# A four-layer graph network: the third layer's edge filter made in the second layer's softmax stage and kept in DRAM

**Profile.** The page is one execution under the profiler, slowest core; times in us unless marked ns, Lnnn a source line. Parts: engine busy times, 40 slices in busy tenths (PEclk is TensorE's granted clock), DMA queues, the critical chain, the costliest instruction groups (busy, mean ns, idle before and its releaser), DMA issues.

```text
span 1089.0 us, 13422 instructions
## 1 busy us (share of the span) xinstructions
PE 926.4 (85%) x5072; PEld 724.6 (67%) x5072; DVE 714.2 (66%) x1444; ACT 433.8 (40%) x770; POOL 189.6 (17%) x136
## 2 busy tenths in 40 slices
PE   6363466899984999999999959999999999999995
PEld 3223466688863666667676745888888888888862
DVE  8579886577776888787878864555554455545333
ACT  2400000344441767676676721333333333343321
POOL 0000000344460436354554200000000000000000
PEclk9775677799996999999999988999999999999998
DMA  7400000000000000000000220000000000030000
GB/s 268 193 3 28 1 2 2 14 1 1 1 2 2 2 4 2 4 2 4 3 4 7 110 68 18 12 20 10 10 10 10 11 13 17 10 126 1 1 1 20
DMA packets 7767, 27.69 MB, mean 25 GB/s; under 512 B 1534, under 2 KB 2066, under 8 KB 6422
## 3 DMA queue, kind: packets, MB, share of 16 engines
q1 hardware_dynamic: 7702, 26.83, 6.9%
HBM read 26.30 MB, written 0.52 MB: 25 GB/s over the span
## 4 chain that ended last, share of the span: by engine, by line
PE 69%; DVE 23%; DMA 3%; ACT 3%; issue 2%; SPq 1%; DVEq 0%; ACTq 0%
PE PS L638 13%; PE PS L639 12%; PE PS L898 11%; PE PS L914 5%; PE PS L913 5%; PE PS L915 5%; DVE MSG L1343 3%; DMA LW<-in_idx_rows 3%; PE PS L632 2%; PE PS L708 2%; PE PS L670 2%; PE PS L900 1%; PE PS L901 1%; PE PS L715 1%; DVE WN L1111 1%
## 5 line engine op out<-in xcount | busy, mean ns | idle before, releaser
L638 PE MATMUL PS<-MSG,EN 128*128 128x512 f32 x512 | 202.3, 395 | 16.7 <-DVE MSG L1343 16.2
L639 PE MATMUL PS<-MSG,EN 128*128 128x512 f32 x512 | 199.7, 390 | 0.0
L638 PEld LDWEIGHTS PS<-MSG,EN 128*128 128x128 f32 x512 | 96.0, 188 | 45.9 <-DVE MSG L1343 23.9
L404 POOL TENSOR_SCALAR EN<-node_row,src_col 128x256 fp32r<-128x256 f32 x64 | 88.0, 1391 | 128.8 <-PE PS L639 128.8
L1443 DVE TENSOR_TENSOR HT<-U,HT 128x512 fp32r<-128x512 f32 x64 | 44.3, 693 | 99.2 <-ACT U L596 99.2
L639 PEld LDWEIGHTS PS<-MSG,EN 128*128 128x128 f32 x512 | 96.1, 188 | 19.7 <-issue 0.2
L593 ACT ACTIVATE MSG<-U 128x512 fp32r<-128x512 f32 x64 | 40.6, 634 | 156.1 <-DVE U L1448 156.1
L913 PE MATMUL PS<-W2S,HT 128*128 128x512 f32 x256 | 99.6, 389 | 0.0
L914 PE MATMUL PS<-W2S,HT 128*128 128x512 f32 x256 | 99.6, 389 | 0.0
L915 PE MATMUL PS<-W2S,HT 128*128 128x512 f32 x256 | 99.6, 389 | 0.0
L1443 DVE TENSOR_TENSOR MSG<-U,MSG 128x512 fp32r<-128x512 f32 x64 | 44.3, 693 | 82.6 <-ACT U L596 82.6
(11 more groups left out here) (276 smaller groups left out, 1887.6 us busy)
## 6 DMA issues: line engine op xcount, KB each, us to landing
LW<-in_idx_rows SPq DMA_DIRECT2D x4, 2048.0 KB, 7.2
L<-in_ea64T SPq DMA_DIRECT2D x32, 128.0 KB, 2.7
WN<-in_L_WT SPq DMA_DIRECT2D x2, 1024.0 KB, 7.5
LW<-in_L_W1ab SPq DMA_DIRECT2D x1, 2048.0 KB, 8.0
WN<-in_L_W SPq DMA_DIRECT2D x2, 1024.0 KB, 5.2
LW<-in_L_W SPq DMA_DIRECT2D x1, 2048.0 KB, 9.6
V<-in_L_b SPq DMA_DIRECT2D x3, 256.0 KB, 7.8
LW<-in_ea20T SPq DMA_DIRECT2D x16, 40.0 KB
```

The source lines that it names most:

```text
L404: last = pool.tensor_scalar(EN[:, b, j], node_row[:], src_col[:, t:t + 1], None, ALU.is_equal)
L638: pe.matmul(o, lhsT, hi, start=start, stop=False, skip_group_check=skip)
L639: return pe.matmul(o, lhsT, lo, start=False, stop=stop, skip_group_check=skip)
```

**Timings so far.**

| what | us |
|---|---|
| median of 3 runs | 1092.03 (1090.59 to 1093.16) |
| profiled execution, its own time | 1090.86 |
| its span | 1089.0 |
| TensorE matmul busy | 926.4 (85%) |
| VectorE busy | 714.2 (66%) |
| ScalarE busy | 433.8 (40%) |
| GpSimd busy | 189.6 (17%) |

**Computes.**

```python
h = relu(layernorm(x))                                    # before every layer
# first layer: normalized adjacency times a dense layer
adj[src, dst] = 1; adj[i, i] = 1
x = x + (d[:, None] * adj * d[None, :]) @ (h @ W.T + b)   # d = 1 / sqrt(row sums of adj)
# second layer: attention with 8 heads
e = leaky_relu(e_src + e_dst, 0.2) * (1 + et_emb[edge_type]) * edge_weight
e = exp(e - segment_max(e, dst)[dst])
x = x + layernorm(segment_sum(h_src * e / segment_sum(e, dst)[dst], dst) + h)
# third layer: tensor products, weighted by an edge filter; messages are gathered by dst and summed by src
hid = softplus(f_ij @ Wf1 + bf1) - log(2)                 # f_ij: 8192 x 20, hid: 8192 x 128
W = (hid @ Wf2 + bf2) * edge_weight[:, None]              # the filter: 8192 x 512 of it is needed
m = [s * W0, dot(v, Y) * W1, outer(s, Y) * W2, v * W3]    # products of node scalars, vectors and Y(r)
x = x + linear(softplus(linear(segment_sum(m, src))))
# fourth layer: two dense layers with mish on every edge, summed by dst, two more on the nodes
```

**Change tried.** The filter of the third layer is made tile by tile into a table in DRAM (64 x 128 x 512 fp32): 40 tiles among the second layer's logit chunks and radix digits, and 24 inside the third layer's own loop, one in every second of its first 48 tiles. The loop loads the filter of each tile from the table, 256 KB, into four buffers. The softplus is one table function on ScalarE, and the low part of its result is made on GpSimd. The edge ends are cast to bytes once, stored to DRAM and broadcast as bytes; a quarter of the first layer's one-hots is made on ScalarE. Logits are reduced chunk by chunk. The radix masks are laid out by column value, so that one comparison with a constant covers all 64 tiles, and the first digit, whose top bit is a sign, uses eight columns instead of sixteen.

```diff
 NB = T // QT
 PART = 32
+KP = 10
+FILTER_A = (0, 2, 5, 8, 11, 14, 17, 20, 22)
+FILTER_R = (22, 24, 26, 28, 30, 32, 34, 37, 40)
...
+        uppers = lambda k: NQ if k else NQ // 2
+        def filter_hid(g):
+            if g < KP:
+                return [EN[:, g % 2, 2 * k:2 * k + 2].rearrange("p a b -> p (a b)") for k in range(2)]
+            return [HT[:, g % 2, k, 0] for k in range(2)]
+        def filter_bank(t):
+            return bank(3 + t % 2) if t < KP * G else bank(6)
+        def filter_stage(t):
+            if t < KP * G:
+                return WN[:, t % 4], f"filter_out{t % 4}", t // 4
+            n = t - KP * G
+            return u(2304 + n % 2 * C, C), f"filter_late{n % 2}", n // 2
+        def loop_tile(t):
+            n = (t - 1) // 2
+            return KP * G + n if t > 0 and t % 2 and n < T - KP * G else None
+        def loop_group(t):
+            g = KP + (t + 4) // 8
+            return g if t % 8 == 4 and g < NG else None
...
+            sp.wait_ge(sem("idx_bytes"), 1)
+            sp.dma_start(rows8.rearrange("a (p c) -> p a c", p=P), idx_bytes[:]).then_inc(sem("rows8"), 16)
...
-            for k in range(4):
-                if k:
-                    sp.wait_ge(sem("rows_cast"), k)
-                load(sp, LW[:].rearrange("p a b -> p (a b)").bitcast(I32),
-                     row(d["idx_rows"][1 - k // 2, (k % 2) * (E // 2):(k % 2 + 1) * (E // 2)]), "rows")
...
+            def rbf(g):
+                if g >= 2:
+                    sp.wait_ge(sem("f_h_ps"), g - 1)
+                sp.dma_start(fT[:, g % 2], d["ea20T"][:, g * GE:(g + 1) * GE]).then_inc(sem(f"in_rbf{g % 2}"), 16)
+            def filter_store(t):
+                stage, name, _ = filter_stage(t)
+                sp.wait_ge(sem("f_ev"), t + 1)
+                sp.dma_start(l2_table[t], stage).then_inc(sem(name), 16)
+            sp.wait_ge(sem("rows8"), 16)
+            load(sp, dst_row[:], row(rows8[1]), "dst_row")
+            load(sp, src_row[:], row(rows8[0]), "src_row")
...
+                rbf(2)
+                rbf(3)
+                for c in range(NCH):
+                    for t in range(FILTER_A[c], FILTER_A[c + 1]):
+                        filter_store(t)
+                        if t % G == G - 1 and t // G + 4 < KP + 2:
+                            rbf(t // G + 4)
+                    if c + 2 < NCH:
+                        types(c // 2 + 1, c % 2, True)
+                for t in range(FILTER_R[0], FILTER_R[-1]):
+                    filter_store(t)
+                    if t % G == G - 1 and t // G + 4 < KP + 2:
+                        rbf(t // G + 4)
...
+                def filter_load(t):
+                    if t >= 4:
+                        sp.wait_ge(sem("l2_msg"), t - 3)
+                    else:
+                        sp.wait_ge(sem(f"filter_out{t}"), 16 * KP)
+                    if t >= KP * G:
+                        _, name, k = filter_stage(t)
+                        sp.wait_ge(sem(name), 16 * (k + 1))
+                    sp.dma_start(WN[:, t % 4], l2_table[t]).then_inc(sem(f"in_filter{t % 4}"), 16)
+                for t in range(T):
+                    filter_load(t)
+                    if t % 8 == 0 and KP + 2 + t // 8 < NG:
+                        rbf(KP + 2 + t // 8)
+                    late = loop_tile(t - 5)
+                    if late is not None:
+                        filter_store(late)
...
+            def filter_low(g):
+                hi, lo = filter_hid(g)
+                pool.wait_ge(sem("f_hi"), g + 1)
+                pool.tensor_tensor(lo, soft[g % 2], f(hi), ALU.subtract).then_inc(sem("f_lo"), 1)
+            if layers > 2:
+                pool.wait_ge(sem("f_split_hi"), 1)
+                pool.tensor_tensor(WF2[:, 1], raw_f[:, 0], f(WF2[:, 0]), ALU.subtract).then_inc(sem("f_split"), 1)
+                pool.wait_ge(sem("f_split"), 1)
+                pool.tensor_tensor(BF2[32:33], raw_f[32:33, 1], f(BF2[32:33]), ALU.subtract).then_inc(sem("f_split"), 1)
+                for g in range(KP):
+                    filter_low(g)
...
+            act.wait_ge(sem("in_idx_runs"), 16)
+            act.activation(idx_bytes[:], idx_runs, ACT.Copy).then_inc(sem("idx_bytes"), 1)
+            def sources(t0, t1):
+                fl = lambda a: a.rearrange("p a b -> p (a b)")
+                for t in range(t0, t1, G):
+                    for j in range(t, t + G):
+                        last = act.activation(fl(SN16[1][:, j:j + 1]), node_row16[:], ACT.Square,
+                                              bias=src_neg[:, T // 2 + j:T // 2 + j + 1])
+                    chain(last)
+                    act.activation(fl(SN16[1][:, t:t + G]), fl(SN16[1][:, t:t + G]), ACT.Relu, bias=1.0,
+                                   scale=-1.0).then_inc(sem("l0_sources"), 1)
             norm("n0")
+            act.wait_ge(sem("src_neg"), 1)
+            sources(0, G)
             transposed("n0", 3, hT)
+            sources(G, 3 * G)
             if layers > 2:
                 rsqrt_guess("r2", r_v, r_y)
-            for k in range(4):
-                act.wait_ge(sem("in_rows"), 16 * (k + 1))
-                rows = (dst_row, src_row)[k // 2]
-                act.activation(rows[:, (k % 2) * (E // 2):(k % 2 + 1) * (E // 2)],
-                               LW[:].rearrange("p a b -> p (a b)").bitcast(I32), ACT.Copy).then_inc(sem("rows_cast"), 1)
+            sources(3 * G, T // 2)
...
+            def filter_soft(g):
+                hi, _ = filter_hid(g)
+                act.wait_ge(sem("f_h_ps"), g + 1)
+                if g >= 2:
+                    act.wait_ge(sem("f_lo"), g - 1)
+                act.activation(soft[g % 2], bank(7), ACT.Softplus, bias=bf1[:, 0:1]).then_inc(sem("f_y"), 1)
+                act.wait_ge(sem("f_y"), g + 1)
+                if g >= 2:
+                    act.wait_ge(sem("f_w_ps"), (g - 1) * G)
+                act.activation(soft[g % 2], soft[g % 2], ACT.Identity, bias=mlog2[:, 0:1]).then_inc(sem("f_ssp"), 1)
+                act.wait_ge(sem("f_ssp"), g + 1)
+                act.activation(hi, soft[g % 2], ACT.Copy).then_inc(sem("f_hi"), 1)
+            def filter_evict(t):
+                stage, name, k = filter_stage(t)
+                act.wait_ge(sem("f_w_ps"), t + 1)
+                if k:
+                    act.wait_ge(sem(name), 16 * k)
+                act.activation(stage, filter_bank(t), ACT.Copy, scale=ew[:, t:t + 1]).then_inc(sem("f_ev"), 1)
...
+                    act.preload_act_table_set("softplus")
+                    act.wait_ge(sem("in_l2_weights"), 80)
+                    act.wait_ge(sem("in_ew"), 16)
+                    filter_soft(0)
+                    filter_soft(1)
+                    for t in range(KP * G):
+                        filter_evict(t)
+                        if t % G == G - 1 and t // G + 2 < KP:
+                            filter_soft(t // G + 2)
+                    act.preload_act_table_set("natural_log_exp_and_others")
...
-                def weights(t, q, free):
-                    act.wait_ge(sem("l2_w_ps"), t + 1)
-                    if free:
-                        act.wait_ge(sem("l2_msg"), t - 1)
-                    act.activation(l2_w[:, q].rearrange("p a b -> p (a b)"), bank(6), ACT.Copy,
-                                   scale=ew[:, bass.ds(t, 1)]).then_inc(sem("l2_w"), 1)
...
-                        if not (end and j == G - 1):
-                            weights(t + 1, (j + 1) % 2, not (start and j == 0))
                         outer(t, j % 2, not (start and j < 2))
                         high(t, j % 2, not (start and j < 2))
-                        if j == 0 and not end:
-                            filt_abs(g + 1)
-                        if j == 1 and not end:
-                            filt_ln(g + 1)
-                act.wait_ge(sem("in_l2_weights"), 80)
-                weights(0, 0, False)
+                        if loop_group(t - 1) is not None:
+                            filter_soft(loop_group(t - 1))
+                        if loop_tile(t - 1) is not None:
+                            filter_evict(loop_tile(t - 1))
...
-            for t in range(T):
+            for t in range(T // 2):
                 if t % (2 * G) == 0:
                     pe.wait_ge(sem("l0_onehots"), t // (2 * G) + 1)
-                for h in range(NH):
-                    m = pe.matmul(bank(h)[:, 0:N], EN16[:, t, h * P:(h + 1) * P], SN16[2 * t // T][:, t % (T // 2)],
-                                  start=t == 0, stop=t == T - 1)
+                if t % G == 0:
+                    pe.wait_ge(sem("l0_sources"), t // G + 1)
+                for k in range(2):
+                    for h in range(NH):
+                        m = pe.matmul(bank(h)[:, 0:N], EN16[:, t + k * (T // 2), h * P:(h + 1) * P], SN16[k][:, t],
+                                      start=t + k == 0, stop=t + k == T // 2)
...
+            def filter_hidden(g):
```

(112 more changed lines are left out.)

**Forecast.** The prediction took three places on the path that sets the end: first layer, second layer's softmax stage, third layer's loop. Terms 15 - 12 + 6 + 5 + 57 = 71 us gave 1021 us; no range, but about 1110 us if slower.

**Outcome.** The kernel now needs 5.0% less time.

The median went from 1091.31 us (1087.37 to 1093.16) to 1036.03 us (1033.94 to 1036.52). The ratio is 0.950, 95% interval 0.947 to 0.953: faster. The span of the profiled execution went from 1089.0 to 1034.7 us. TensorE is busy for as long as before (926.5 us), VectorE for 665.7 instead of 714.2, ScalarE for 448.6 instead of 433.8.

The account below looks back on a forecast made before the run.

Parts of the forecast that it names:

- The loop's floor: Third layer's loop, tiles that make no filter: VectorE's chain with latencies put at 3.25 us a tile, 3.04 of it busy.
- The price of a filter tile left in the loop: Third layer's first 48 tiles: every second makes its filter at about 3.95 us, so they average 3.65 with fp32 products.
- The gain of the third layer: Third layer: 64 tiles fall from 281 us to 227, gain 54, and 3 more at its start, 57 together.
- What the old loop hung on: Old third-layer loop, 4.39 us a tile: forty tiles lose four of sixteen TensorE matmuls; VectorE loses the split, 0.61 each.
- The logit stage: Second layer's softmax stage: 22 filter tiles between logit chunks add about 26 us of TensorE; 12 us expected lost.
- The radix stage: Second layer's radix digits: 6 us returned by cheaper masks and a higher granted clock.
- The first layer: First layer: byte copy removes the casts ahead of the root; one-hots counted by 36 to 38 us, not 53; gain 15.
- The end of the second layer: End of the second layer's softmax stage: about 5 us of filter preparation leave the path.
- The way to a slower kernel: TensorE stalls the softmax stage behind stores and evictions, loop waits for DRAM filter tiles, 1.4 us more each: about 1110.

**Why the prediction was right in direction and near in size, and where its steps missed.**

Forecast: 71 us less, 1021 us. Measured: 55 us less, 1036.0. The main cause of the gain is the third layer's loop over 64 tiles. It took 17.61 us for four tiles while it made its own filter and 13.1 once no filter is left in it; the third layer up to its last sum fell by 48.3 us. Against that, the second layer's logit stage, into which 22 filter tiles were moved, became 20.4 us longer. The two steps that missed most are these: the third layer's gain came out 9 us too large in the forecast, and the cost of the logit stage 8 us too small.

- **The loop's floor: right.** The forecast put VectorE's message work with latencies at 3.25 us a tile without a filter. The last tiles, which make none, run at 3.27, with VectorE busy for 47.33 of 50 us.
- **The price of a filter tile left in the loop: right.** Forecast 3.65 us on average for the first 48 tiles, measured 3.70 (29.6 us for eight). With three of the four products of each filter tile taken away these tiles took 3.39: of the 0.43 us over a tile without a filter, the three products, which stand on TensorE between one tile's sums and the next gather, make 0.31.
- **The gain of the third layer: too large, 57 us forecast.** The loop, from the last product of its node tables to its last sum, went from 283.8 to 236.3 us, 47.5. The forecast set 281 us of the old loop, its start included, against 64 times the steady pace of the new one, 227. At the measured pace the tiles make 48 x 3.70 + 16 x 3.27 = 230 us; the other 6 us are the loop's ends, which the forecast left out: the first message is complete only 7.7 us behind the tables, and the last sums end 4 us behind the message of the last tile but one. At the start 2 us were gained, not the 3 that the forecast added on top.
- **What the old loop hung on: only half seen.** The forecast counted four products on TensorE and a split on VectorE. In the kernel before, each piece of the filter taken away alone or on top of the others gave a part of its length: three products a tile 0.73 us a group of four tiles, VectorE's split 1.27 (both together 1.99), then the fp32 product 0.75 and ScalarE's softplus 0.89. All four gave 3.63 us, and the kernel without them took 1033.4 us against 1092 before, 52 us of the difference in the third layer. Leaving one product and one eviction a tile, they make up most of the 4.5 us between 17.61 and 13.1. No one engine paced the old loop; the chain of waits went through TensorE for one half of a group and VectorE for the other, and ScalarE's softplus, which the forecast did not count, held at least as much as three products a tile.
- **The logit stage: mis-sized, 12 us forecast, 20.4 measured.** The forecast added 26 us of filter products to TensorE's 9.9 and set that against 24 us. The stage itself lasted only 20.8, and at its start the products run at the lower granted clock (0.50 up to 84 us, where the first fp32 pair took 2.0 us instead of 1.05, products 0.43 instead of 0.23). TensorE is busy for 38.97 of 41.1 us, 3 more than the 36 forecast. With the 22 filter tiles moved behind this stage it took 24.0 us, so 17.2 us are theirs; of the other 3.2, which came with the chunk-wise reduction and the reordered loads, the parts were not told apart.
- **The radix stage: 6 us forecast, 5.9 measured**, with 18 filter tiles in it. The size came out, but as a net with a cost that the forecast put at nothing: at the stage's end the Exp of the logits begins 3.3 us after they are ready, behind the last filter evictions and a function-table load of 1.28 us in ScalarE's queue, where it followed at once before. Against this stand cheaper masks (VectorE is busy for 61.6 us instead of 70.0), a higher granted clock (0.80 instead of 0.69) and more products; these were not taken apart, so the match is in part luck. The stage has no room for more: with all 40 filter tiles in it instead of 18 it was 24.4 us longer.
- **The first layer: right in its main cause, the root behind the casts; 15 us forecast.** The scaled product began 13.3 us earlier. With the root alone moved ahead of the last cast in the old kernel it began 8.75 us earlier and the kernel took 1082.4 us, so two thirds of this gain is the order of ScalarE's queue. The Trainium skill states in "TensorE: Matmul & The Clock Gate" (Architectural detail) that ScalarE's queue is strictly first in, first out. The trace agrees: in the old kernel the sums for the root were ready at 43.64 us and it ran at 53.06, right behind the cast. The forecast expected the one-hots to be counted by 36 to 38 us instead of 53. That misread the old kernel: its count ended at 37.75 us already, and at 36.74 in the new one; what came at 53 was the root. Of the last 4.6 us, 4.0 are the root's sums, ready at 39.67 us, because VectorE takes up the counts at 36.86 us, where in the old kernel other work held it until 40.76. The forecast also missed that 2.0 us go back before the logits: VectorE's target one-hots, 4.88 us, wait for GpSimd's split and now stand ahead of the update of x.
- **The end of the second layer: right, 5 us forecast, 5.2 measured.** The preparation of the first filter group, which stood on the chain behind the last sums, is gone from there.
- **Not forecast: 3.9 us in the rest of the kernel**, which the change does not touch. From the third layer's last product to the end the old kernel took 448.4 us and the new one 444.6. But the old kernel took 444.3 there with only VectorE's split cut and 448.4 with one filter product, so this part takes either length where nothing in it was edited, and the difference does not come from the change. Of it, 1.7 us lie in the last node product (7.15 or 8.85 us) and 1.3 in the first gather of the fourth layer (2.11 or 3.45), both with a lower granted clock where they are longer (0.81 and 0.56 instead of 1.00). That these 3.9 us brought the total nearer to the forecast is luck.
- **The way to a slower kernel did not come.** Stores of filter tiles landed in 2.0 us and their loads in 2.6 (medians), and the trace shows no wait of VectorE for a filter load in the loop.

**What to carry to other kernels.**

Work moved ahead is paid for where it lands: set it against the length of that very stage and its own granted clock, not against an average, and look for a stage where its engine truly waits. A loop whose chain passes through several engines gains from each piece taken off, but only a part of its length; cut one piece at a time, then together, before saying what paces it. Times of whole runs can hold differences from parts that the edit does not touch, so read the gain from the stretch where the edit works. And before rebuilding a data path, see whether a short operation on the critical chain merely stands behind a long one in its engine's queue.

**What the runs showed of the hardware that was not expected.**

Taking work from TensorE left a stage as long as it was: with a quarter of the filter products the logit stage had a granted clock of 0.50 instead of 0.87 (the 1.2 GHz level for its whole length), and took 40.5 instead of 41.1 us, though loads and evictions were then on its chain too. GpSimd took 1.25 us to subtract 512 columns in a single partition and 1.27 us in 128, so here the one-row operation on the chain was as dear as the full one. ScalarE's switch from the softplus table to that of Exp took 1.28 us on the chain, and with the evictions ahead of it held the Exp for 3.3 us.
